# MLP-0 gates sent in eight spaced pieces, and a transpose set ahead of a query product

## The chip, the core and the metric

The kernel runs on one NeuronCore of a Trainium2 chip. A core has five engines with an instruction stream each: TensorE (PE in the profile; its weight loads are PEld), VectorE (DVE), ScalarE (ACT), GpSimd (POOL) and SyncE (SP, which here only issues DMAs). The engines meet through semaphores. The metric is the device time of one execution in microseconds (us); smaller is better.

## The reference

Two transformer layers over x of 128 sequences of 32 tokens with 128 features, each conditioned on one vector per sequence. Cut to what matters:

```
tp = silu(cond) @ Wt + bt                 # shift, scale, gate for attention and MLP of layer 0
h  = layernorm(x) * (1 + scale_msa) + shift_msa
x  = x + gate_msa * attention(h)          # 16 heads of 8
h  = layernorm(x) * (1 + scale_mlp) + shift_mlp
x  = x + gate_mlp * (gelu(h @ W1 + b1) @ W2 + b2)
h  = film(rmsnorm(x), cond)               # layer 1
x  = x + softmax(Q K^T / sqrt(128)) V @ proj_w + proj_b      # one head of 128
h  = film(rmsnorm(x), cond)
x  = x + gelu(h @ mlp_w1 + mlp_b1) @ mlp_w2 + mlp_b2
```

## The kernel before

x stays in SBUF as X, 128 partitions x 32 tiles of 128 features. The work goes in 8 groups of 4 tiles (512 tokens, NG = 8), and in four phases: attention 0, MLP 0, attention 1, MLP 1. The order on each engine is written by hand; each engine has a block with a function per step, and the steps of one phase run as a few peeled groups around a hardware loop of two groups a turn. A group's place in all phases is gg = phase * 8 + g. The normalised rows of a group (xhat) are prepared about three groups ahead of their matmuls, and modulated rows (hA, then h) two groups ahead.

How the gates come in: gate_msa and gate_mlp are computed per sequence, stored to a DRAM scratch (gates_d) and read back broadcast over the 32 tokens into the tile `gate`. The gates of attention 0 come one group at a time (L296). Those of MLP 0 come at the end of attention 0 in four DMAs of 512 KB, one for each group of 32 partitions, all 32 tiles at once (L330, semaphore gates_in[1]); POOL waits for all four before the first `add_gated` of the phase. They stand in SP's queue behind the last `spread_v` (L313), which carries the values that the last group's `weigh0` needs.

The end of attention 0 on PE: `scores0`, `scores_T`, `weigh0(7, half 0)`, `project0(6)`, `scores_T`, one chunk of MLP 0's `up(0)`, `weigh0(7, half 1)` (L1204). Then `rows_T(10)` (L1094), `up(1)` in chunks around `output_T(7)` (L1218) and `project0(7)` (L1225), `fold_qk` (L1386), `down(0)` (L1338). A chunk of `up` needs the Gelu of the group before to have read its bank (ACT L957); `output_T` needs VectorE's normalised output (L697), `project0` the copy `move_o` (ACT L949), which stands behind four Gelus on ACT.

MLP 0 turns rows without PE: VectorE transposes xhat in 32x32 blocks into xT (L602), SP stores xT to a scratch in DRAM (L339) and reads it back in four DMAs (L344) as hTs, and VectorE modulates (hA, L608). This is `exchange` on SP. On VectorE one step is xT, statistics (L565), hA, aggregation, v_sb (L585); POOL then makes rstd (L373) and shift, ACT applies them (xhat, L879), and the next xT can start.

Attention 1 on PE, in the order of its `attention1(g)`: `rows1(g)` (values, L1353), `scores1(g)` (L1363), `queries1(g + 1)` (L1345, needs h(g + 1) of POOL), `wait_values1(g - 1)` (a wait for pt1_ready, v1_moved and x_updated, which are VectorE's), `rows_T(g + 2)` (four transposes of xhat, L1094), `values1(g - 1)` (L1379). VectorE: softmax statistics (L706 to L711), `move_v1` (L730), `modulate` (hA, L594), normalisation (L716 to L723), `update` of X (L623). POOL: `scale_rows(g + 3)` (xhat, L487), `add_shift(g + 2)` (h, L386), `power1(g + 4)` (rstd, L494); in its first step also `add_gated(1, 7)` (L409, L411) of the last group of MLP 0. ACT: `sum_squares` (L1055), `exps1` (L1046), `move_q1` (L1066).

Of the kernel before, what the change touches and what calls it, by code (L numbers as in the profile page):

```python
# [22 lines left out]
D = 128  # L23
NB = 128
L = 32
# [3 lines left out]
TB = P // L  # L29
NT = NB * L // P  # L30
TG = 4
NG = NT // TG
GB = TG * TB
GN = TG * P
# [24 lines left out]
def build(nc, x, cond, weights, columns, rows, out):  # L59
    with ExitStack() as ctx:  # L60
        def sb(name, shape):
            return ctx.enter_context(nc.sbuf_tensor(name, shape, F32))

        def sem(name):
            return ctx.enter_context(nc.semaphore(name))

        gates_d = nc.dram_tensor("gates_scratch", [TB, 2, NT, D], F32, kind="Internal").ap()
# [5 lines left out]
        gate = sb("gate", [P, 2, NT, D])  # L73
# [52 lines left out]
        def group1(t, b):  # L126

            return L * ((b + 2 * (t % 2)) % TB)
# [13 lines left out]
        gates_in = [sem(f"gates_in{i}") for i in range(2)]  # L142
# [17 lines left out]
        s_ready, s_copied, pv_done = sem("s_ready"), sem("s_copied"), sem("pv_done")  # L160
# [34 lines left out]
        def exchanged(gg, phase):  # L195

            return gg - 11 if phase == 1 else gg - 20
# [4 lines left out]
        def wait(eng, s, n):  # L202

            if not isinstance(n, int) or n > 0:
                eng.wait_ge(s, n)
# [12 lines left out]
        def known(g, low, high):  # L218

            return not isinstance(g, int) or low <= g < high  # L220

        def x_group(gg):

            if isinstance(gg, int):
                g = gg % NG
                return slice(g * TG, (g + 1) * TG)
            return bass.ds(((gg) % NG) * TG, TG)
# [37 lines left out]
        def _(sp):  # L265
# [54 lines left out]
            for g in range(1, NG):  # L320
# [3 lines left out]
                if g == NG - 2:  # L324
# [1 line left out]
                    sp.wait_ge(q_ready, NG)  # L326
                    at, up0 = W_AT["Wqkv"][0], W_AT["W1_0"][0]
                    sp.dma_start(W[:, at:at + 2 * D], weights[:, up0:up0 + 2 * D]).then_inc(wup_in, 16)
            for b in range(TB):
                sp.dma_start(gate[L * b:L * (b + 1), 1, :, :].rearrange("p t d -> p (t d)"),  # L330
                             gates_d[b, 1, :, :].rearrange("t d -> (t d)").unsqueeze(0)
                             .broadcast_to([L, NT * D])).then_inc(gates_in[1], 16)

            def exchange(gg, phase):

                n, p = exchanged(gg, phase), gg % 2
                sp.wait_ge(hT_ready, gg + 1)
                wait(sp, t_loaded, 16 * TB * n)
                sp.dma_start(turned_d[p].rearrange("i s j f -> (i s) (j f)"), xT[:, p, :]).then_inc(t_stored, 16)  # L339
                sp.wait_ge(t_stored, 16 * (n + 1))  # L340
                if n > 1:
                    sp.wait_ge(hA_ready, gg - 1)
                for j in range(TB):
                    sp.dma_start(hTs[L * j:L * (j + 1), p, :].rearrange("s (i f) -> s i f", i=TB),  # L344
                                 turned_d[p, :, :, j, :].rearrange("i s f -> s i f")).then_inc(t_loaded, 16)

            for n in range(7):
                exchange(NG + 3 + n, 1)
            for g in range(NG - 1):
                if g < 5:  # L350
                    exchange(3 * NG + 3 + g, 3)
                sp.wait_ge(x_updated, 3 * NG + 2 + g)
                sp.dma_start(ov[:, x_group(g), :], X[:, x_group(g), :]).then_inc(out_done, 16)
# [8 lines left out]
        def _(pool):  # L362
# [6 lines left out]
            def power(gg, p, skipped=0):  # L369

                pool.wait_ge(v_ready, gg + 1)
                wait(pool, xhat_ready, gg - 1)
                pool.tensor_tensor(rstd[:, p, :], v_sb[:, p, :], minus_half[:, :], ALU.pow).then_inc(pool_chain, 1)  # L373
                pool.wait_ge(pool_chain, gg + 2 - skipped)
                pool.tensor_tensor(shift[:, p, :], mk[:, p, :], rstd[:, p, :], ALU.mult).then_inc(rstd_ready, 1)  # L375

            def add_shift(gg, p, phase=0, g=-1):

                pool.wait_ge(hA_ready, gg + 1)
                if phase == 0:  # L380
                    wait(pool, v0_ready, g + 1)
                elif phase == 2:
                    pool.wait_ge(s1_ready, g + 1)
                else:
                    pool.wait_ge(u_ready, NC * ((phase // 2) * NG + g + 1))
                pool.tensor_tensor(by_seq(h[:, p, :]), by_seq(hA[:, p, :]),  # L386
                                   B[:, seqs(gg)].unsqueeze(2).broadcast_to([P, GB, L]), ALU.add).then_inc(h_ready, 1)
# [16 lines left out]
            def add_gated(phase, g):  # L404

                gg = phase * NG + g
                pool.wait_ge(y_used, gg + 2)
                at = x_group(g) if isinstance(g, int) else bass.ds((gg + NG) % NG * TG, TG)
                pool.tensor_tensor(by_tile(yG[:, :]), by_tile(yG[:, :]), gate[:, phase, at, :], ALU.mult).then_inc(xg_ready, 1)  # L409
                pool.wait_ge(xg_ready, gg + 1)  # L410
                pool.tensor_tensor(X[:, at, :], X[:, at, :], by_tile(yG[:, :]), ALU.add).then_inc(x_updated, 1)  # L411
# [92 lines left out]
            def mlp(phase):  # L504
                def step(g, p):
                    gg = phase * NG + g
                    first = isinstance(g, int) and g == 0
                    if phase == 1 and first:
                        power(gg + 3, 1 - p)
                        add_shift(gg + 2, p, phase, g)  # L510
                        pool.wait_ge(gates_in[0], 16 * NG)
                        add_gated(0, 7)
                        return
                    if first:
                        add_shift(gg + 2, p, phase, g)
                    elif not (isinstance(g, int) and g == 1) and (phase == 1 or g < NG - 1):
                        add_shift(gg + 1, 1 - p, phase, g - 1)
                    if phase == 1:
                        power(gg + 3, 1 - p)
                    elif known(g, 0, 5):  # L520
                        power(gg + 3, 1 - p, NG)
                    if phase == 1:
                        if isinstance(g, int) and g == 1:
                            pool.wait_ge(gates_in[1], 16 * TB)
                        add_gated(1, g - 1)
                        if isinstance(g, int) and g == NG - 1:
                            add_shift(gg + 2, p, phase, g)
                    else:
                        keep(phase, g, p)
                return step  # L530
# [553 lines left out]
        def _(pe):  # L1084
# [4 lines left out]
            def rows_T(gg, p):  # L1089

                pe.wait_ge(xhat_ready, gg + 1)
                wait(pe, hA_ready, gg)
                for t in range(TG):
                    last = pe.transpose(hT_ps[:, P * t:P * (t + 1)], xhat[:, p, P * t:P * (t + 1)], ident[:, :])  # L1094
                last.then_inc(hT_ready, 1)
# [261 lines left out]
            def scores1(g, p):  # L1357
                pe.wait_ge(q1_moved, g + 1)
                wait(pe, p1_ready, g)
                for t in range(TG):  # L1360
                    for b in range(TB):
                        at, to = slice(P * t + L * b, P * t + L * (b + 1)), group1(t, b)
                        last = pe.matmul(bank[7][to:to + L, L * t:L * (t + 1)], Qs[:, p, at], h[:, p, at],  # L1363
                                         start=True, stop=True)
                last.then_inc(s1_ready, 1)

            def wait_values1(g):
                pe.wait_ge(pt1_ready, g + 1)
                pe.wait_ge(v1_moved, g + 1)
                if isinstance(g, int) and g == 0:  # L1370
                    pe.wait_ge(y_used, 2 * NG + 1)
                else:
                    pe.wait_ge(x_updated, 2 * NG + g + 1)
# [47 lines left out]
            def attention1(g, p):  # L1421
                first = isinstance(g, int) and g == 0
                if first:
                    pe.wait_ge(g_ready, NC * NG)
                    pe.wait_ge(wqk_copied, 1)
                    queries1(g, p)
                rows1(g, p)
                if first:
                    down(1, 7, 1)
                    rows_T(2 * NG + g + 2, p)  # L1430
                scores1(g, p)
                if known(g, 0, NG - 1):
                    queries1(g + 1, 1 - p)
                if not first:
                    wait_values1(g - 1)
                    rows_T(2 * NG + g + 2, p)
                    values1(g - 1, 1 - p)

            group_steps(pe, mlp(1), first=2)
# [48 lines left out]
```

## Time and profile before

| what | value |
|---|---|
| median of 3 runs | 254.36 us (253.97 to 254.98) |
| profiled execution, its own time | 256.31 us |
| profiled execution, span from first to last instruction | 254.4 us |
| PE, DVE, ACT, POOL busy | 233.3, 167.6, 158.7, 154.2 us |
| DMA moved | 24.32 MB |

The span is what the trace's rows add up to. The profiled execution took 1.9 us more than its span, and 1.95 us more than the median of the runs without a profile. Times in the rows are from the start of the span. The phases end near 99 (attention 0), 161 (MLP 0), 194 (attention 1) and 254 us.

### The profile page before, as it was taken

How to read it: one execution, taken by the hardware profiler on the slowest of the kernel's cores; microseconds unless marked ns; L12 is line 12 of the kernel's file. 1: busy time of each engine (PE TensorE's matmuls, PEld its weight loads, DVE VectorE, ACT ScalarE, POOL GpSimd, SP SyncE). 2: the span in 40 equal slices, each digit the busy share in tenths (PEclk: the TensorE clock that was granted, in tenths of full speed). 3: DMA queues.
4: the chain of work that ended last, by engine and by line, in shares of the span. 5: the costliest groups of instructions: out<-in, count | busy, mean ns of one | idle time of the engine just before them, and what ended most of it. 6: DMA issues, size and time to landing. Idle time of an engine off the chain costs nothing.

```text
span 254.4 us, 10119 instructions
## 1 busy us (share of the span) xinstructions
PE 233.3 (92%) x3871; PEld 174.4 (69%) x3871; DVE 167.6 (66%) x519; ACT 158.7 (62%) x396; POOL 154.2 (61%) x173
## 2 busy tenths in 40 slices
PE   5899799969999995699999999988988999999995
PEld 5676587767877863476667777856655567777775
DVE  7898797987989995245556656367879355563102
ACT  5469777856777758176444566797886575554340
POOL 4486756584775868235765567998786535553310
PEclk9999999999999999599999999999999999999999
DMA  6933434234246389033122212100000035323112
GB/s 200 327 108 95 129 114 120 92 109 129 94 129 221 106 202 206 13 96 109 46 82 82 69 56 82 41 3 6 1 3 3 0 92 159 119 94 117 41 44 82
DMA packets 25468, 24.32 MB, mean 96 GB/s; under 512 B 2656, under 2 KB 19808, under 8 KB 25312
## 3 DMA queue, kind: packets, MB, share of 16 engines
q1 hardware_dynamic: 24576, 21.70, 28.6%
q10 hardware_dynamic: 864, 2.24, 2.8%
q8 instruction: 18, 0.29, 0.5%
q14 instruction: 10, 0.08, 0.1%
HBM read 14.63 MB, written 7.73 MB: 88 GB/s over the span
## 4 chain that ended last, share of the span: by engine, by line
PE 61%; issue 9%; DVE 8%; POOL 7%; DMA 5%; SPq 5%; ACT 2%; DVEq 1%; POOLq 1%; ACTq 1%
PE y_trio L1338 15%; PE pair L1126 8%; PE bank L1126 4%; PE bank L1204 4%; PE y_trio L1126 4%; PE pair L1174 3%; PE bank L1094 3%; POOL h L386 3%; PE y_trio L1186 3%; PE bank L1345 3%; PE y_trio L1225 3%; PE bank L1154 2%; PE pair L1141 2%; POOL rstd L373 2%; DVE stats L565 2%
## 5 line engine op out<-in xcount | busy, mean ns | idle before, releaser
L1338 PEld LDWEIGHTS y_trio<-W,Kx 128*128 128x128 f32 x496 | 57.7, 192 | 6.4 <-issue 6.4
L879 ACT ACTIVATE xhat<-X,shift,rstd 128x128 f32 (+1 forms) x88 | 36.8, 483 | 37.7 <-POOL shift L375 37.7
L1338 PE MATMUL y_trio<-W,Kx 128*128 128x128 f32 x496 | 58.1, 275 | 0.0
L386 POOL TENSOR_TENSOR h<-hA,B 128x512 f32<-128x512 f32 x31 | 32.5, 1047 | 37.4 <-DVE hA L608 25.0
L373 POOL TENSOR_TENSOR rstd<-v_sb,minus_half 128x4 f32<-128x4 f32 x24 | 24.5, 1020 | 13.9 <-DVE v_sb L585 8.0
L1126 PE MATMUL pair<-h,W 128*128 128x512 f32 x62 | 29.8, 598 | 0.0
L394 POOL TENSOR_TENSOR Ss<-Sc,smax 128x512 f32<-128x512 f32 x16 | 16.8, 1050 | 19.3 <-DVE smax L637 19.1
L602 DVE STREAM_TRANSPOSE xT<-xhat 128x512 f32<-128x512 f32 x12 | 8.5, 711 | 25.5 <-ACT xhat L879 25.5
L409 POOL TENSOR_TENSOR yG<-yG,gate 128x512 f32<-128x512 f32 x16 | 20.3, 1269 | 6.9 <-DVE yG L619 5.9
L1204 PE MATMUL bank<-Vx,PT 128*32 128x36 f32 x1024 | 15.3, 202 | 9.0 <-issue 5.0
L1204 PEld LDWEIGHTS bank<-Vx,PT 128*32 128x32 f32 x1024 | 12.4, 110 | 14.3 <-issue 9.3
L411 POOL TENSOR_TENSOR X<-X,yG 128x512 f32 (+1 forms) x16 | 20.7, 1295 | 2.2 <-POOL yG L409 1.8
L1126 PEld LDWEIGHTS pair<-h,W 128*128 128x128 f32 x62 | 11.8, 195 | 13.4 <-issue 13.4
L957 ACT ACTIVATE Kx<-pair,col 128x512 f32<-128x512 f32 x32 | 20.2, 675 | 0.7 <-PE pair L1126 0.7
L565 DVE BATCH_NORM_STATS2 stats<-X 128x6 f32<-128x128 f32 (+1 forms) x96 | 20.2, 273 | 0.0
L1174 PE MATMUL y_trio<-Kx,Qs 32*32 32x128 f32 x512 | 18.5, 273 | 0.4 <-issue 0.4
L1174 PE MATMUL pair<-Kx,Qs 32*32 32x128 f32 x512 | 17.4, 271 | 0.5 <-issue 0.5
L1126 PE MATMUL bank<-h,W 128*128 128x512 f32 x30 | 16.7, 641 | 0.6 <-POOL h L386 0.6
L594 DVE TENSOR_TENSOR hA<-bank,A 128x512 f32<-128x512 f32 x19 | 12.8, 675 | 5.7 <-PE bank L1094 5.7
L627 DVE TENSOR_TENSOR X<-y_trio,xg 128x512 f32<-128x512 f32 x7 | 4.8, 692 | 17.7 <-PE y_trio L1338 17.7
L619 DVE TENSOR_TENSOR yG<-y_trio,row 128x512 f32<-128x512 f32 x16 | 10.8, 675 | 7.9 <-PE y_trio L1225 4.0
L934 ACT ACTIVATE Sc<-y_trio 128x512 f32<-128x512 f32 x16 | 9.6, 598 | 9.9 <-PE y_trio L1174 9.9
(171 smaller groups left out, 508.4 us busy)
## 6 DMA issues: line engine op xcount, KB each, us to landing
turned_scratch<-xT SPq DMA_DIRECT2D x12, 256.0 KB, 2.0
hTs<-turned_scratch SPq DMA_DIRECT2D x48, 64.0 KB, 2.0
values_scratch<-Vs SPq DMA_DIRECT2D x8, 288.0 KB, 2.2
Vx<-values_scratch SPq DMA_DIRECT2D x32, 72.0 KB
gate<-gates_scratch SPq DMA_DIRECT2D x8, 256.0 KB
gate<-gates_scratch SPq DMA_DIRECT2D x4, 512.0 KB, 8.9
out<-X SPq DMA_DIRECT2D x7, 256.0 KB, 2.3
Kx<-Ks SPq DMA_DIRECT2D x24, 64.0 KB, 1.9
```

The lines of the kernel that those rows point to most:

```text
L373: pool.tensor_tensor(rstd[:, p, :], v_sb[:, p, :], minus_half[:, :], ALU.pow).then_inc(pool_chain, 1)
L386: pool.tensor_tensor(by_seq(h[:, p, :]), by_seq(hA[:, p, :]), B[:, seqs(gg)].unsqueeze(2).broadcast_to([P, GB, L]), ALU.add).then_inc(h_re ...
L394: pool.tensor_tensor(by_seq(Ss[:, half, 1, :]), by_seq(Sc[:, :]), smax[:, 1, :].unsqueeze(2).broadcast_to([P, TB * HQ, L]), ALU.subtract). ...
L409: pool.tensor_tensor(by_tile(yG[:, :]), by_tile(yG[:, :]), gate[:, phase, at, :], ALU.mult).then_inc(xg_ready, 1)
L411: pool.tensor_tensor(X[:, at, :], X[:, at, :], by_tile(yG[:, :]), ALU.add).then_inc(x_updated, 1)
L565: last = dve.bn_stats(stats[:, t, :], X[:, x_tile(gg, t), :])
L879: last = act.activation(to, from_, ACT.Identity, bias=shift[:, p, t:t + 1], scale=rstd[:, p, t:t + 1])
L957: act.activation(gT[:, p, n, :], bank[2 + n][:, :], ACT.Gelu, bias=bias).then_inc(g_ready, 1)
L1126: last = pe.matmul(bank[2 + n][:, :], w(f"W1_{phase // 2}", n), h[:, p, :], start=True, stop=True)
L1174: last = pe.matmul(bank[4 + odd(b)][at:at + L, P * (b % TB):P * (b % TB + 1)], Qs[rows_of, p, L * b:L * (b + 1)], Kx[rows_of, p, :, L * b: ...
L1204: last = pe.matmul(to, PT[:, odd(b), from_:from_ + L], Vx[:, p, :, at_v(b, n):at_v(b, n) + VW], start=True, stop=True)
L1338: last = pe.matmul(y[t // 2][:, P * t:P * (t + 1)], gT[:, p, n, P * t:P * (t + 1)], w(f"W2_{phase // 2}", n), start=(n == 0), stop=(n == N ...
```

## The change

Gates of MLP 0: instead of four DMAs of 512 KB in a row, eight pieces of one group each, four DMAs of 64 KB (32 partitions x 512 floats) a piece. Each piece waits for the one before to have landed. Piece 0 is issued where the four stood, piece 1 after `weigh0(7, 0)` is done, piece 2 after `weigh0(7, 1)`, and pieces 3 to 7 behind the first five `exchange` calls of MLP 0. POOL waits in every step of MLP 0 for the pieces that its `add_gated` reads, not once for all.

Attention 1 on PE: `rows_T(g + 2)` and `wait_values1(g - 1)` come ahead of `queries1(g + 1)`.

```diff
-            for b in range(TB):
-                sp.dma_start(gate[L * b:L * (b + 1), 1, :, :]..., gates_d[b, 1, :, :]...).then_inc(gates_in[1], 16)
+            def spread_gates1(n):
+                wait(sp, gates_in[1], 16 * TB * n)
+                for b in range(TB):
+                    sp.dma_start(gate[L * b:L * (b + 1), 1, x_group(n), :].rearrange("p t d -> p (t d)"),
+                                 gates_d[b, 1, x_group(n), :].rearrange("t d -> (t d)").unsqueeze(0)
+                                 .broadcast_to([L, GN])).then_inc(gates_in[1], 16)
+            spread_gates1(0)
+            sp.wait_ge(pv_done, 2 * NG - 1)
+            spread_gates1(1)
+            sp.wait_ge(pv_done, 2 * NG)
+            spread_gates1(2)
...
             for n in range(7):
                 exchange(NG + 3 + n, 1)
+                if n < NG - 3:
+                    spread_gates1(n + 3)
...
-                        if isinstance(g, int) and g == 1:
-                            pool.wait_ge(gates_in[1], 16 * TB)
+                        pool.wait_ge(gates_in[1], 16 * TB * g)
                         add_gated(1, g - 1)
...
                 scores1(g, p)
+                if not first:
+                    rows_T(2 * NG + g + 2, p)
+                    wait_values1(g - 1)
                 if known(g, 0, NG - 1):
                     queries1(g + 1, 1 - p)
                 if not first:
-                    wait_values1(g - 1)
-                    rows_T(2 * NG + g + 2, p)
                     values1(g - 1, 1 - p)
```

SP's queue at the end of attention 0 and the start of MLP 0, before (L313 is the last spread of values, L330 the gates, L339 and L344 an exchange):

```order
L313 DMA Vx<-values_scratch 32x4x144 x3
L330 DMA gate<-gates_scratch 32x4096 x4
L339 DMA turned_scratch<-xT 128x512 [waits hT_ready]
L344 DMA hTs<-turned_scratch 32x4x128 [waits t_stored]
L344 DMA hTs<-turned_scratch 32x4x128 x3
L339 DMA turned_scratch<-xT 128x512 [waits t_loaded,hT_ready]
```

The same place in the changed kernel (L334 is a gate piece, L349 and L354 an exchange):

```order
L334 DMA gate<-gates_scratch 32x512 x4
L334 DMA gate<-gates_scratch 32x512 [waits gates_in1,pv_done]
L334 DMA gate<-gates_scratch 32x512 x3
L334 DMA gate<-gates_scratch 32x512 [waits gates_in1,pv_done]
L334 DMA gate<-gates_scratch 32x512 x3
L349 DMA turned_scratch<-xT 128x512 [waits hT_ready]
L354 DMA hTs<-turned_scratch 32x4x128 [waits t_stored]
L354 DMA hTs<-turned_scratch 32x4x128 x3
L334 DMA gate<-gates_scratch 32x512 [waits gates_in1]
L334 DMA gate<-gates_scratch 32x512 x3
L349 DMA turned_scratch<-xT 128x512 [waits t_loaded,hT_ready]
```

Four issues became twelve ahead of the first exchange, two of the groups behind a wait for PE, and four stand behind each of the first five exchanges.

PE in the loop of attention 1, before, one group (L1353 rows1, L1363 scores1, L1345 queries1, L1094 rows_T, L1379 values1):

```order
L1353 MATMUL pair<-wvp,h 32x129 [waits bias1_ready,v1_moved]
L1353 MATMUL pair<-wvp,h 32x129 x15
L1358 REGISTER_ALU
L1363 MATMUL y_trio<-h,Qs 32x32 [waits p1_ready,q1_moved]
L1363 MATMUL y_trio<-h,Qs 32x32 x15
L1345 MATMUL bank<-h,wqk 128x512 [waits q1_moved,h_ready]
L1373 REGISTER_ALU [waits v1_moved,pt1_ready]
L1091 REGISTER_ALU [waits x_updated]
L1094 MATMUL bank<-ident,xhat 128x128 [waits hA_ready,xhat_ready]
L1094 MATMUL bank<-ident,xhat 128x128 x3
L1379 MATMUL y_trio<-Vs,PT 32x128 x16
```

The same group in the changed kernel (L1364 rows1, L1374 scores1, L1105 rows_T, L1356 queries1, L1390 values1):

```order
L1364 MATMUL pair<-wvp,h 32x129 [waits bias1_ready,v1_moved]
L1364 MATMUL pair<-wvp,h 32x129 x15
L1369 REGISTER_ALU
L1374 MATMUL y_trio<-h,Qs 32x32 [waits p1_ready,q1_moved]
L1374 MATMUL y_trio<-h,Qs 32x32 x15
L1105 MATMUL bank<-ident,xhat 128x128 [waits hA_ready]
L1105 MATMUL bank<-ident,xhat 128x128 x3
L1384 REGISTER_ALU [waits v1_moved,pt1_ready]
L1356 MATMUL bank<-h,wqk 128x512 [waits q1_moved,h_ready,x_updated]
L1390 MATMUL y_trio<-Vs,PT 32x128 x16
```

The transposes no longer stand behind the query product and its wait for h; the query product now also stands behind the wait for x_updated.

## Rows read from the trace of the kernel before

**Rows 1.** Chain that ended last, 97 to 113 us: start us, us, what.
```profile
98.99 5.03 issue
104.02 0.57 PE bank L1204 x20
...
109.40 0.89 PE y_trio L1225 x8
...
112.23 0.13 PE bank L1387 x2
```

**Rows 2.** TensorE's waits in the whole run: us in total, times, longest.
```profile
PE bank L1204 <- issue: 5.0, 1, 5.0
```

**Rows 3.** DMA queues, 94 to 101.4 us: packets, MB, share of 16 engines.
```profile
q1 hardware_dynamic: 147, 1.57, 99.9%
```

**Rows 4.** DMA queues, 101.4 to 104 us.
```profile
q8 instruction: 1, 0.02, 3.3%
```

**Rows 5.** The page: one queue, and two issues with KB each and us to landing.
```profile
q8 instruction: 18, 0.29, 0.5%
...
hTs<-turned_scratch SPq DMA_DIRECT2D x48, 64.0 KB, 2.0
...
gate<-gates_scratch SPq DMA_DIRECT2D x4, 512.0 KB, 8.9
```

**Rows 6.** DMA engines' busy tenths, 87.3 to 89.1 us, 40 slices of 0.045 us.
```profile
DMA  0000000000087999999979799994200954000020
```

**Rows 7.** Busy by stage: PE, PEld, DVE, ACT, POOL, then TensorE's clock, DMA share, GB/s.
```profile
104.00:108.70 4.70, 4.68 (x31) 3.10 (x32) 1.47 (x3) 0.47 (x1) 1.05 (x1) 0.50 0.01 3
```

**Rows 8.** Timeline, end of attention 0: start us, us, engine, line, what.
```profile
90.86 1.82 SPq L330 DMA_DIRECT2D gate<-gates_scratch  x4
...
100.30 0.69 ACT L957 ACTIVATE Kx<-bank,col 128x512 f32<-128x512 f32 x1
...
102.03 0.70 ACT L957 ACTIVATE Kx<-y_trio,col 128x512 f32<-128x512 f32 x1
...
108.23 0.60 ACT L949 ACTIVATE OTs<-y_trio 128x512 f32<-128x512 f32 x1 [5.51 <-PE y_trio L1218]
```

**Rows 9.** Timeline, MLP 0, VectorE and SP of one step and the next.
```profile
126.09 0.71 DVE L602 STREAM_TRANSPOSE xT<-xhat 128x512 f32<-128x512 f32 x1 [2.33 <-ACT xhat L879]
...
128.86 1.73 SPq L344 DMA_DIRECT2D hTs<-turned_scratch  x4
...
133.71 0.71 DVE L602 STREAM_TRANSPOSE xT<-xhat 128x512 f32<-128x512 f32 x1 [2.84 <-ACT xhat L879]
...
135.51 0.69 DVE L608 TENSOR_TENSOR hA<-hTs,A 128x512 f32<-128x512 f32 x1 [0.34 <-DVE stats L565]
```

**Rows 10.** Timeline, attention 1, the loop of one group.
```profile
181.06 1.02 POOL L494 TENSOR_TENSOR rstd<-v_sb,minus_half 128x4 f32<-128x4 f32 x1
...
181.16 1.12 PE L1345 MATMUL bank<-h,wqk 128*128 128x512 f32 x2
...
182.12 0.60 PE L1094 MATMUL bank<-ident,xhat 128*128 128x128 f32 x4
...
182.40 1.04 POOL L487 TENSOR_TENSOR xhat<-X,rstd 128x512 f32<-128x512 f32 x1 [0.33 <-POOL rstd L494]
...
182.97 0.69 DVE L594 TENSOR_TENSOR hA<-bank,A 128x512 f32<-128x512 f32 x1 [0.53 <-PE bank L1094]
...
183.93 1.05 POOL L386 TENSOR_TENSOR h<-hA,B 128x512 f32<-128x512 f32 x1 [0.48 <-DVE hA L594]
...
185.03 1.12 PE L1345 MATMUL bank<-h,wqk 128*128 128x512 f32 x2 [0.39 <-POOL h L386]
```

**Rows 11.** Busy by stage as in rows 7, five groups of attention 1.
```profile
169.35:188.80 19.45, 17.49 (x519) 12.40 (x510) 15.91 (x46) 16.82 (x97) 16.31 (x17) 1.00 0.01 3
```

**Rows 12.** Timeline, the end of attention 1 on TensorE.
```profile
192.96 0.63 PE L1094 MATMUL bank<-ident,xhat 128*128 128x128 f32 x4 [0.67 <-issue]
...
194.11 1.12 PE L1126 MATMUL bank<-h,W 128*128 128x512 f32 x2
```

More of the change, by code:

```diff
@@ L328, in _ @@
                     sp.dma_start(W[:, at:at + 2 * D], weights[:, up0:up0 + 2 * D]).then_inc(wup_in, 16)
-            for b in range(TB):
-                sp.dma_start(gate[L * b:L * (b + 1), 1, :, :].rearrange("p t d -> p (t d)"),
-                             gates_d[b, 1, :, :].rearrange("t d -> (t d)").unsqueeze(0)
-                             .broadcast_to([L, NT * D])).then_inc(gates_in[1], 16)
+            def spread_gates1(n):
[9 more added lines that the diff above has]
+            spread_gates1(2)
             def exchange(gg, phase):
```

## The prediction

> **What bounds the kernel now.** I read the page first for where TensorE falls behind, then the chain of waits, then each place on that chain in the timeline. PE is the bound for most of the span, so what counts is where it stands still or paces along with another engine. The list of PE's waits over the whole run has one outlier: 5.0 us in a single wait that no semaphore explains ("issue") at L1204 [rows 2]. The reader is to see in the chain that it lies inside `weigh0(7, half 1)`: the step stops at 98.99, and its last 20 matmuls run at 104.02 [rows 1]. A step that stops between two of its own matmuls, with nothing to wait for, has by my reading run out of instructions.
>
> The DMA queues support that. From 94 to 101.4 us the queue that SP and its gates use fills the 16 engines to 99.9%, and no other queue moves a packet [rows 3]. Only then does one packet of the instruction queue q8 pass [rows 4], and PE goes on at 104.02. The page counts 18 such packets, 0.29 MB or 16 KB each, over the run [rows 5]; only one has a long issue wait beside it. I therefore take the stall to be a block of PE's instructions held behind the four gate DMAs of 512 KB, which were issued from 90.86 [rows 8] and took 8.9 us to land [rows 5].
>
> The stall has a tail: from 104 to 108.7 PE is busy all the time at a granted clock of 0.50, the 1.2 GHz level [rows 7], after standing still for 5 us.
>
> MLP 0 is then paced by VectorE's step: from one xT to the next is 133.71 - 126.09 = 7.62 us [rows 9], a loop through POOL and ACT. A shift of its start is handed through unchanged. In attention 1 the chain is a loop over engines: query product 181.16, transposes 182.12, hA on VectorE 182.97, h on POOL 183.93, next query product 185.03 [rows 10], 3.87 us a group. Each stands behind the one before; POOL idles 0.33 and 0.48, PE 0.39 [rows 10]. MLP 1 is PE's own again.
>
> **The change, part by part.**
>
> *The gates.* A piece is 256 KB in rows of 2 KB. The trace shows the same size in attention 0's gates, for one near 88 us: the engines are busy for about 16 slices of 0.045 us, 0.7 us [rows 6]. So with piece 0 alone in flight at 94 us the instruction block has the engines almost to itself. It needs to be in by 98.99, and I take it to be. How early it is asked for the trace doesn't say: if only late, part of the stall remains. Bounds: 5.03 saved, or nothing.
>
> What PE reaches then is limited by ACT, which did not stall. The first Gelu of MLP 0 ends at 100.30 + 0.69 = 100.99 and the fourth at 102.03 + 0.70 = 102.73 [rows 8]. `weigh0` ends near 98.99 + 0.28 (half of 0.57 [rows 1], as those 20 ran at half clock). Then PE turns rows, waits about a microsecond for the first Gelu, does one chunk and `output_T`, and ACT copies the output behind its fourth Gelu. That copy took 0.60, and from its start at 108.23 to `project0` at 109.40 are 1.17 [rows 1, 8], partly at half clock. From `project0` to the end of `fold_qk`, at full clock, are 112.36 - 109.40 = 2.96 [rows 1]. So `fold_qk` would end between 102.73 + 0.65 + 2.96 = 106.34 and 102.73 + 1.17 + 2.96 = 106.86, where it was 112.36: 5.5 to 6.0 us earlier. I take 5.8, as at full clock the handover should be near the shorter value. VectorE's first xT follows `fold_qk`, so MLP 0's loop starts 5.8 us earlier.
>
> The added work: 32 DMAs in place of 4. SP issues four in 1.82 us [rows 8], so each exchange is followed by about 1.8 us of issuing. An exchange's reads end their issue at 128.86 + 1.73 = 130.59 [rows 9]; with four more SP is free at 132.4, before the next xT ends at 134.42. The reads land about 2.0 after issue [rows 5], 132.6, and hA starts at 135.51 for another reason (VectorE's own statistics [rows 9]): 2.9 us of cover, as the pieces stand behind the reads. If that cover went, every microsecond of delay would count five times. The waits for PE in SP's queue (pieces 1 and 2) hold back the first exchange alone, whose xT comes after both. POOL's wait is for a piece issued three steps before. I cost all of this at nothing, as rows 9 show SP with time to spare. The Trainium skill speaks for larger transfers: DMA: Bandwidth & Descriptors, section Bandwidth, asks to batch DMAs to 1 MiB or more, and a piece is a quarter of that in four DMAs. By it the 28 further issues, at 1.82 / 4 = 0.46 us, would cost 12.7 us if they stood on the path (259.1 in place of 246.4); the rows put them beside it.
>
> *The turned order in attention 1.* The four transposes no longer wait for h. The loop above is cut: hA of two groups ahead can start once VectorE has done its softmax statistics and `move_v1`, and h is ready well before its query product. What is left is each engine's own work. Over five groups from 169.35 to 188.80, 3.89 a group, PE is busy 17.49, ACT 16.82, POOL 16.31, VectorE 15.91 us [rows 11]: 3.50, 3.36, 3.26 and 3.18 a group. POOL's contains about 1 us of `add_gated`, so it has 3.07 to do in a later group and one pause of 0.33 between rstd and xhat that its own dependence makes [rows 10], 3.4 in all. PE's busy time includes modelled ends that overlap. So the group goes to between 3.4 and, if another wait is as long as the old one, 3.89. I take 3.5, PE's row: 5 x 0.39 = 1.95 us. Added to that, the last transposes, at 192.96 after an issue wait of 0.67 behind `wait_values1` [rows 12], now run inside that wait; the MLP product at 194.11 then gains up to their 0.55, of which I take 0.25, as it also waits for the last `move_v1`. Sum 2.2, bounds 0 and 5 x 0.49 + 0.55 = 3.0.
>
> The new wait: the query product now stands behind x_updated, VectorE's last instruction of the group before. If VectorE is late, the query product is, and behind it the values, the next scores and ACT's copy. With VectorE busy 3.18 of 3.5 there is about 0.3 of cover.
>
> **The sum.** Against the profiled execution: span 254.4 - 5.8 - 2.2 = 246.4, its own time 256.31 - 8.0 = 248.3. Runs without a profile have a median of 254.36, 1.95 below the profiled time; taking the same 8.0 off gives 246.4. MLP 1 has nothing to lose or win.
>
> **The rivals.**
>
> *The block comes late all the same* (part of the stall stays). For it: when the block is asked for is not in the trace, and pieces 1 and 2 are issued just around 96 and 99. Against it: 17 other packets of that queue passed with no such wait beside them [rows 2, 5]. A stall of 1 to 3 us gives, as ACT's wait of one microsecond hides part of it, 247.2 to 249.5. 0.14.
>
> *The turn brings nothing*, because VectorE's update or POOL takes the loop's place at 3.85 us or so: 254.4 - 5.8 = 248.6, with up to 1 us less, 247.6. For it: four engines lie within 0.3 of each other, so small delays chain. Against: the old loop ran through all of them in series. 0.14.
>
> *The stall isn't the gates' doing.* After a loop the next block might be asked for only when PE gets there; it would then take 5 us with idle DMA engines too. For it: the packet passes 2.4 us after PE stops. Against: the gate queue held the engines at 99.9% until just then [rows 3, 4]. Then the stall and its clock stay, 254.4 - 2.2 = 252.2. 0.10. The Trainium skill has a rule that would lead there: in DMA: Bandwidth & Descriptors, section Queues, rings and completion order, each DMA engine goes round-robin between the queues that have work, a packet at a time, so that a fetch would wait for one packet of the gates and not for all. The trace does not agree, if the fetch was asked for before 98.99: no packet but q1's passed between 94 and 101.4 us.
>
> *Slower:* the pieces hold the exchanges. Place: SP's queue in MLP 0, where turned rows of the next group stand behind a piece. If a piece landed like the present gate DMAs, 8.9 us [rows 5], the store and the reads behind it would come up to 6.9 late, less the cover of 2.9 [rows 5, 9], 4.0 for each of five exchanges: 254.4 - 8.0 + 20 = 266. It decides against the change from a landing of about 2.0 + 2.9 + 1.6 = 6.5 us on (five times 1.6 are the 8.0). Against it: 0.7 us of engine time a piece [rows 6], and 512 KB times four stood in one row then. 0.05.
>
> **How the numbers follow.** The forecast, both parts working, has 0.54, with its own range of 245.4 to 247.6. The rest above adds to 0.43, and 0.03 is for what I have not thought of. Predicted is 246.4. The range reaches down to the lower bounds of both parts (254.4 - 6.0 - 3.0 = 245.4, less 0.4 for the spread of runs) and up over the two middle rivals: 245.0 to 249.6; outside lie the stall that stays, the slower case and a little more. About 0.5%, 1.3 us, is what a measurement can tell from no change. Faster holds the forecast and the first three rivals, 0.92; no change 0.03; slower 0.05.
>
> **What would show it.** In the changed profile PE should have no issue wait above 1 us at `weigh0`, and no slice at half clock near 100 us; the q8 packet should pass before 99 us; `fold_qk` should end near 106.5. MLP 0's xT should stay 7.6 apart, and hA should still follow the statistics. In attention 1 query products should be 3.5 apart, with POOL or PE without idle time. The prediction is wrong if the stall stays with the engines idle, if hA waits for the reads of an exchange, or if the query product waits for VectorE's update each group.

## The result, and the profile after

The changed kernel takes 246.2 us (median of 4 runs, 246.01 to 246.78); the kernel before, beside it, took 254.67 (4 runs, 253.97 to 256.05). The ratio is 0.9665, with a 95% interval of 0.962 to 0.971. The profiled execution took 246.01 us, its span is 244.2. One run of the kernel before in the first job of experiments, of 258.14 us, was in a slower state of the chip and is not counted below. In the changed kernel's lines `weigh0` is L1215, `up` L1137, `project0` L1236, `fold_qk` L1397 and L1398, xT L613, hA L619, a gate piece L334, and in attention 1 `rows_T` L1105, `queries1` L1356, `rows1` L1364, `scores1` L1374, `values1` L1390.

The page's clock row of the changed kernel has no slice below 9; the stretch at 0.50 [rows 7] is gone:

```profile
PEclk9999999999999999999999999999999999999999
```

Of TensorE's waits between 85 and 130 us (us in total, times, longest), the issue wait [rows 2] has gone, and the longest one left is for the first Gelu of MLP 0:

```profile
PE bank L1137 <- ACT Kx L968: 1.4, 1, 1.4
```

The DMA queues of the changed kernel say why. From 89 to 93.7 us only the queue of SP moves data, with piece 0 in it; then, from 93.7 to 93.8, one packet of the instruction queue starts with nothing beside it:

```profile
q1 hardware_dynamic: 717, 0.58, 42.5%
```
```profile
q8 instruction: 1, 0.02, 65.8%
```

The packet starts at 93.76. Before, it had to wait until 101.4 [rows 3, 4].

The chain of the changed kernel at the end of attention 0 (start us, us, what) is now ACT's Gelus, the copy of the output and PE's run from `project0` to `fold_qk`; the issue wait of 5.03 [rows 1] is not in it:

```profile
97.07 1.28 ACT L968
98.37 0.70 ACT Kx L968
...
101.59 0.98 PE y_trio L1236 x8
...
104.52 0.13 PE bank L1398 x2
104.67 0.29 DVE wqk L817
...
105.03 0.62 DVE xT L613
```

In the timeline of the same stretch the fourth Gelu ends at 100.09 + 0.70 = 100.79, and the copy starts at 100.77:

```profile
100.09 0.70 ACT L968 ACTIVATE Kx<-y_trio,col 128x512 f32<-128x512 f32 x1
100.77 0.60 ACT L960 ACTIVATE OTs<-y_trio 128x512 f32<-128x512 f32 x1
```

In attention 1 the chain is PE alone: one group of it, and the query product that opens the next. In the row by stage (PE, PEld, DVE, ACT, POOL, clock, DMA share, GB/s) of the five groups from 162.30 to 179.75, PE is busy 17.14 of 17.45 us, where it was 17.49 of 19.45 [rows 11]:

```profile
172.43 0.59 PE bank L1105 x4
173.01 0.86 PE bank L1356 x2
173.87 0.60 PE y_trio L1390 x32
174.47 1.02 PE pair L1364 x32
175.49 0.31 PE y_trio L1374 x29
175.80 0.59 PE bank L1105 x4
176.38 0.86 PE bank L1356 x2
```
```profile
162.30:179.75 17.45, 17.14 (x511) 11.88 (x511) 15.93 (x45) 16.17 (x92) 16.12 (x17) 1.00 0.01 3
```

To see where the 10.2 us between the two spans come from, I cut both traces at the same five events. Two rows more are needed for it, the last turned hA of MLP 0, in the trace of before and in that of after,

```profile
161.72 0.69 DVE L608 TENSOR_TENSOR hA<-hTs,A 128x512 f32<-128x512 f32 x1 [1.50 <-DMA hTs<-turned_scratch]
```
```profile
153.99 0.69 DVE L619 TENSOR_TENSOR hA<-hTs,A 128x512 f32<-128x512 f32 x1 [1.49 <-DMA hTs<-turned_scratch]
```

and the first product of MLP 1, at 194.11 before [rows 12] and here after:

```profile
183.94 1.13 PE L1137 MATMUL bank<-h,W 128*128 128x512 f32 x2 [0.23 <-DVE Vs L741]
```

| from | to | before | after | gain |
|---|---|---|---|---|
| start | end of the fourth Gelu | 102.73 [rows 8] | 100.79 | 1.94 |
| fourth Gelu | end of `fold_qk` | 112.36 - 102.73 = 9.63 | 104.65 - 100.79 = 3.86 | 5.77 |
| `fold_qk` | last turned hA | 161.72 - 112.36 = 49.36 | 153.99 - 104.65 = 49.34 | 0.02 |
| last turned hA | first product of MLP 1 | 194.11 - 161.72 = 32.39 | 183.94 - 153.99 = 29.95 | 2.44 |
| MLP 1 | end of the span | 254.4 - 194.11 = 60.29 | 244.2 - 183.94 = 60.26 | 0.03 |

The second and the fourth row are the change: 8.2 us. The first is not: the first gate DMA, with which the change begins, was issued at 90.86 before [rows 8] and at 89.00 after, so 1.86 of the 1.94 were there already. It lies in attention 0, where the two executions waited differently for the same DMA, the spread of the keys. TensorE's waits up to 92 us, before and after:

```profile
PE bank L1204 <- DMA Kx<-Ks: 2.1, 2, 1.5
```
```profile
PE bank L1215 <- DMA Kx<-Ks: 0.4, 1, 0.4
```

The profiled execution of before was 1.6 us above its median here (256.31 against 254.67), so I take it to have had more of these waits than its other runs, which left no trace. Two later traces with the same attention 0 bear that out: they issue the first gate DMA at 89.45 and 89.67, with 0.7 and 1.4 us of such waits. That is how I read that the spans are 10.2 apart and the medians 8.5.

### The profile page after: what moved, and what is told of

Its sections match the earlier page's. It is cut to its first block, busy times and chain, and to the rows that moved or that the text cites. A ratio compares the mean times of both kernels' runs of the same rounds, so it can differ in the third digit from the quotient of the medians.

```text
span 244.2 us, 10157 instructions
## 1 busy us (share of the span) xinstructions
PE 231.7 (95%) x3871; PEld 173.1 (71%) x3871; DVE 167.5 (69%) x519; ACT 158.7 (65%) x396; POOL 153.9 (63%) x173
## 4 chain that ended last, share of the span: by engine, by line
PE 63%; DVE 8%; issue 8%; ACT 8%; POOL 5%; DMA 3%; SPq 2%; ACTq 1%; DVEq 1%; POOLq 0%
PE y_trio L1349 11%; PE pair L1137 6%; PE bank L1215 4%; PE pair L1185 4%; ACT xhat L890 3%; PE bank L1137 3%; PE y_trio L1197 3%; PE y_trio L1137 3%; PE y_trio L1236 3%; POOL rstd L385 3%; PE bank L1105 3%; PE pair L1152 3%; PE bank L1144 3%; PE pair L1364 3%; DVE stats L576 2%
## 5 line engine op out<-in xcount | busy, mean ns | idle before, releaser
L1137 PE MATMUL pair<-h,W 128*128 128x512 f32 x62 | 29.4, 592 | 0.0
L613 DVE STREAM_TRANSPOSE xT<-xhat 128x512 f32<-128x512 f32 x12 | 8.5, 711 | 26.3 <-ACT xhat L890 26.3
L1137 PEld LDWEIGHTS pair<-h,W 128*128 128x128 f32 x62 | 11.5, 190 | 13.4 <-issue 13.4
L1137 PE MATMUL bank<-h,W 128*128 128x512 f32 x30 | 15.9, 613 | 2.3 <-ACT Kx L968 1.4
L1215 PEld LDWEIGHTS bank<-Vx,PT 128*32 128x32 f32 x1024 | 12.1, 109 | 6.9 <-issue 3.0
L1215 PE MATMUL bank<-Vx,PT 128*32 128x36 f32 x1024 | 14.9, 200 | 1.7 <-DVE Ss L656 0.9
L1137 PE MATMUL y_trio<-h,W 128*128 128x512 f32 x30 | 15.3, 592 | 0.0
L968 ACT ACTIVATE Kx<-bank,col 128x512 f32<-128x512 f32 x16 | 10.8, 672 | 6.8 <-PE bank L1137 6.8
```

Source lines behind the costliest of these rows:

```text
L968: act.activation(gT[:, p, n, :], bank[2 + n][:, :], ACT.Gelu, bias=bias).then_inc(g_ready, 1)
L1137: last = pe.matmul(bank[2 + n][:, :], w(f"W1_{phase // 2}", n), h[:, p, :], start=True, stop=True)
L1215: last = pe.matmul(to, PT[:, odd(b), from_:from_ + L], Vx[:, p, :, at_v(b, n):at_v(b, n) + VW], start=True, stop=True)
```

## The experiments

Each job ran the kernel before beside the others; its medians were 254.75 for the first four kernels (12 runs), 254.96 for the next three and 254.39 for the last three (11 runs each).

**The gates alone, and the turned order alone.** The first kernel has the gate pieces with attention 1 as it was, the second the turned order with the four old gate DMAs.

```diff
                 scores1(g, p)
+                if not first:
+                    rows_T(2 * NG + g + 2, p)
+                    wait_values1(g - 1)
                 if known(g, 0, NG - 1):
                     queries1(g + 1, 1 - p)
                 if not first:
-                    wait_values1(g - 1)
-                    rows_T(2 * NG + g + 2, p)
                     values1(g - 1, 1 - p)
```

> The kernel before with the gate pieces alone; the order of attention 1 stays. Held theory (PE's instruction block waits behind the gate DMAs): no issue wait above 1 us at weigh0, no half clock near 100 us, fold_qk about 5.8 us earlier, time 254.5 - 5.8 = 248.7. Late-request theory (the block is asked for only when PE runs out): the 5 us stall stays, 254.5.

> The kernel before with rows_T and wait_values1 ahead of queries1 alone; the four gate DMAs stay. Turn theory: query products 3.5 us apart in place of 3.89, gain 2.2 to 2.4, time 252.2; the 5 us stall stays in its place. Rival (another engine takes the loop's place at once): 3.8 apart, 254.

Measured: the gates alone 248.63 us (248.26 to 249.39, ratio 0.9744, 0.969 to 0.9799), the order alone 251.84 (251.3 to 252.16, ratio 0.9863, 0.9811 to 0.9916). With the gates alone no issue wait is left, and the query products still wait for POOL's h (us in total, times, longest):

```profile
PE bank L1356 <- POOL h L398: 1.4, 3, 0.7
```

With the order alone the stall and the slice at half clock stay. Its chain (start us, us, what):

```profile
96.61 0.54 PE bank L1204 x40
97.15 5.31 issue
102.46 0.58 PE bank L1204 x20
```

So each part brings its own gain, 6.1 and 2.9 us; together they make 9.0 against 8.5 measured for both, which the spreads of the runs allow. The rivals in which one part brings nothing fall.

**What holds the block: the size of a packet, or what is queued?** The next kernel leaves the gates in the old place and without spacing, but in eight DMAs of 256 KB with rows of 2 KB, the row of a piece. The one after it keeps four DMAs of 512 KB with rows of 16 KB, but sends each only when the one before has landed, and the second and third also only after the halves of `weigh0(7)`.

```diff
+                for a in range(2):
+                    sp.dma_start(gate[...].rearrange("p (n a t) d -> p a n (t d)", a=2, t=TG)[:, a], ...
```
```diff
             for b in range(TB):
+                if b in (1, 2):
+                    sp.wait_ge(pv_done, 2 * NG - 2 + b)
+                wait(sp, gates_in[1], 16 * b)
                 sp.dma_start(gate[L * b:L * (b + 1), 1, :, :]...
```

> The kernel before; the same 2 MB of gates at the same place in one row without waits, but in rows of 2 KB (eight DMAs of 256 KB that take every second group) in place of 16 KB. Theory that the amount queued holds the block: the queue is still full to about 100 us, the stall stays at 3 to 5 us, time 252 to 254.5. Theory that the size of a packet holds it: the block passes between small packets, no issue wait above 1 us, time 248.7. Late request: 254.5 with the engines idle before the block passes.

> The kernel before; the four DMAs of 512 KB with rows of 16 KB, each after the one before has landed, the second and third also after weigh0(7, 0) and weigh0(7, 1). Amount theory: when the block is asked for, near 94 us, only 512 KB are queued, so the stall is under 1 us, 248.7, up to 2 more if the first exchange waits for the last of them. Packet theory: the block still waits for packets of 1.3 us each, a stall of 1 to 3 us, 250 to 252. Late request: 254.5.

Measured: 254.65 us (253.82 to 255.88, 10 runs, ratio 0.9993, 0.9967 to 1.0018) and 249.34 (248.64 to 251.01, ratio 0.9791, 0.9725 to 0.9857). With small rows the stall stays:

```profile
PE bank L1205 <- issue: 4.7, 1, 4.7
```

From 89 to 99.5 us only SP's queue moves packets, though they are now 1568; from 99.5 to 102 the instruction packet passes:

```profile
q1 hardware_dynamic: 1568, 2.15, 101.5%
```
```profile
q1 hardware_dynamic: 194, 0.34, 69.4%
q8 instruction: 1, 0.02, 3.5%
```

With the spaced large loads there is no issue wait, and from 93.9 to 94.0 the packet of q8 starts alone. So it is the amount queued at one time that counts: cutting it into small rows without spacing does not help. What 512 KB still in flight would do the spaced run does not show, as its first load had been moved by then. Nor is a block that is asked for late in any case the cause: then the spaced loads would have left the stall. One detail differs from my first reading: in the small-row run 0.34 of the 2 MB was still to be moved when the block passed, so it waited for most of the queue, not until it was empty.

**Other data in the gates' place.** The changed kernel, with 2 MB or 1 MB of the weights loaded behind the first gate piece into a buffer that nobody reads.

```diff
             spread_gates1(0)
+            for b in range(4):                        # 2 in the second kernel
+                sp.dma_start(spare[L * b:L * (b + 1), :], weights[L * b:L * (b + 1), 0:4096]).then_inc(spare_in, 16)
             sp.wait_ge(pv_done, 2 * NG - 1)
```

> The changed kernel, with 2 MB of other data (four DMAs of 512 KB, rows of 16 KB, out of the weights into a buffer that nobody reads) put on SP's queue right behind the first gate piece. Nothing waits for them until the end. If the amount that is queued ahead of TensorE's instruction block is what holds it, the stall comes back without any change to the gates: 2.25 MB at the old rate of 2 MB in 7.4 us empty the queue near 100.4 us, the q8 packet passes behind that, PE waits 4 to 5 us in weigh0 and the clock falls afterwards: 250 to 252 us. If it was something in the gate load itself (its source, its broadcast, PE or GpSimd waiting for gates), the time stays at 246 to 247 and PE shows no issue wait there.

> The same with 1 MB of other data (two DMAs of 512 KB). If the wait is as long as the queue in front, 1.25 MB empty it near 96.7 us and the packet ends near 98.1, against PE running dry near 97.1: an issue wait of about 1 us, much of it inside the wait for the first Gelu that is there anyway, so 246.2 to 247.0 us. If any large transfer makes the block late by a fixed amount, the wait is as long as with 2 MB and the time 250 to 252.

Measured: 251.93 us (250.05 to 252.69, ratio 0.9872, 0.9816 to 0.9929) with 2 MB, 248.43 (247.12 to 249.39, ratio 0.9751, 0.9694 to 0.9807) with 1 MB. TensorE's waits with 2 MB and with 1 MB:

```profile
PE bank L1219 <- issue: 5.2, 1, 5.2
```
```profile
PE bank L1219 <- issue: 2.6, 1, 2.6
```

The stall is back without a gate being touched, and half the data make half of it. The expectation for 1 MB missed: I had said about 1 us of wait, and 246.2 to 247.0 us. The packet came when expected (its trace runs 1.5 us later from attention 0 on, and the packet ends at 98.40 + 1.36 = 99.76, against 98.1 + 1.5), but PE goes on only at 101.08, 1.3 us later. The same step is 1.5 us with 2 MB (101.21 to 102.69) and 1.2 before (102.81 to 104.02). I had left it out. The rate that both expectations use, 2 MB in 7.4 us, is also too high: in these 7.4 us the queue moved 1.57 MB [rows 3].

The traces of all these runs can be set side by side, counted from a fixed place in PE's program, the start of `weigh0(7, half 0)`, here before and in the changed kernel:

```profile
95.08 0.77 PE L1204 MATMUL bank<-Vx,PT 128*32 128x36 f32 x64
```
```profile
93.13 0.77 PE L1215 MATMUL bank<-Vx,PT 128*32 128x36 f32 x64
```

The second column is what was put on SP's queue from the first gate DMA on, up to the next load that waits; a part of it had moved by the time the block was asked for.

| run | queued | packet starts after `weigh0(7, 0)` | PE's issue wait |
|---|---|---|---|
| changed kernel | 0.25 MB | 93.76 - 93.13 = 0.63 us | none |
| spaced 512 KB | 0.5 MB | 93.97 - 93.34 = 0.63 | none |
| with 1 MB of weights | 1.25 MB | 98.40 - 94.55 = 3.85 | 2.6 |
| small rows | 2.0 MB | 99.55 - 93.74 = 5.81 | 4.7 |
| order alone | 2.0 MB | 99.89 - 93.24 = 6.65 | 5.3 |
| before | 2.0 MB | 101.42 - 95.08 = 6.34 | 5.0 |
| with 2 MB of weights | 2.25 MB | 99.84 - 93.51 = 6.33 | 5.2 |

In all seven traces without the stall, those of the kernels below too, the packet starts 0.57 to 0.69 us after `weigh0(7, half 0)`. Counted from the first gate DMA it is 4.4 to 4.8 us, so the packet goes with PE's place in its program and not with the gates. In the runs with the stall it is 3.2 to 6.0 us later than the 0.63, and each stall is as long as that, less 0.5 to 0.7 us: that is all the slack there is between the fetch and PE running dry.

**The large loads, spaced, with the turned order.** Is cutting the gates into 32 DMAs worth something by itself?

> The four spaced 512 KB gate loads of 16 KB rows together with the turned order. If only the amount in front of the instruction block counts, this is as fast as the changed kernel with its 32 small loads: 246.2 +- 0.5 us. If small pieces have a worth of their own (the runs with the gates alone were 248.63 and 249.34, with intervals that overlap), it is 246.7 to 247.2.

> The changed kernel once more, beside the other two on the same chip: 246.2 +- 0.4 us. It is the yardstick for them.

Measured on the same chip: 246.8 us (245.93 to 248.82, 6 runs) against 246.37 for the changed kernel again (245.76 to 246.75, 6 runs). The medians lie 0.4 apart and the ranges overlap; whether small pieces are worth a few tenths stays open. Nearly all of the gain is the spacing.

**`fold_qk` in the wait that is left.** In the changed kernel PE stands still for 1.4 us before the first Gelu, and VectorE's first xT waits behind the copies of `fold_qk`'s result until 105.03. Here `fold_qk` moves into PE's wait, and the copies ahead of `update(0, 7)`.

```diff
                         modulate(gg + 2, p)
-                        update(0, 7, 1)
                         dve.wait_ge(wqk_ready, 1)
...
+                        update(0, 7, 1)
                         return
...
                         rows_T(NG + 2, 0)
+                        fold_qk()
                         up(1, 1, 1, (0,))
...
-                    else:
-                        fold_qk()
```

> The changed kernel, with fold_qk moved ahead of the wait for the first Gelu, where PE stands still for 1.4 us, and VectorE's two copies of its result moved ahead of update(0,7). My theory: the gates' gain ended at fold_qk because VectorE's first xT waits behind its copies until 105.03, though xT's input is there at 102.90 and VectorE is free at 103.30. So xT starts about 1.7 us earlier; GpSimd is busy until 106.07 and starts the next power 1.35 earlier; the loop of 7.6 us hands that through: about 244.9 us (244.5 to 245.3). Rival: the chain through the Gelus, down and GpSimd's update sets the pace of MLP 0 at that point all the same, and the time stays at 246.2 +- 0.4.

> fold_qk and its copies early, once more, beside the changed kernel on the same chip. Its trace had xT 1.7 us earlier and the MLP loop 1.0 us earlier, counted from the issue of the first gate piece, but its median was only 0.2 below. If the trace is right, the median is 0.8 to 1.2 below the changed kernel's in this job; if the loop gave the time back, 0 to 0.4.

Measured: 245.97 us (244.75 to 246.36, 6 runs, ratio to before 0.9647, 0.9606 to 0.9688), and in the second job 245.55 (245.02 to 246.84, 6 runs, ratio 0.966, 0.9619 to 0.9701) beside 246.37. The first result, 0.2 below the changed kernel, was short of what I expected; its profiled execution had 2.9 us of waits for the keys' spread in attention 0, against 0.4, which says nothing of its other five runs. In the second job both traces issue the first gate piece at the same time (89.44 for the changed kernel, 89.47 for this one), and the first turned hA of MLP 0, here in the same order, is 1.07 us earlier:

```profile
113.02 0.69 DVE L619 TENSOR_TENSOR hA<-hTs,A 128x512 f32<-128x512 f32 x1 [0.34 <-DVE stats L576]
```
```profile
111.95 0.69 DVE L619 TENSOR_TENSOR hA<-hTs,A 128x512 f32<-128x512 f32 x1 [0.34 <-DVE stats L576]
```

The spans are 244.6 and 243.6. Over both jobs the means are 245.69 (12 runs) and 246.31 (10 runs of the changed kernel), 0.6 apart with a standard error of 0.2 from their spreads. It is a little faster than both kernels: the traces say 1.0 us, the runs 0.6 +- 0.4.

## Why the prediction held, point by point

- *The stall is an instruction block held behind the gates.* Shown. The stall follows the amount that is queued and not the gates as such: 2 MB of weights bring it back, spaced loads of both sizes tried take it away. What was taken without proof, that the block is asked for early enough, held by a small margin: in the changed kernel it starts at 93.76 with the queue idle, and the table leaves 0.5 to 0.7 us of slack. The rivals that the block comes late all the same, or that the stall isn't the gates' doing, fall.
- *Round-robin.* By the rule that I set beside this rival (the Trainium skill, DMA: Bandwidth & Descriptors, section Queues, rings and completion order) the block would have waited for one packet of the gates. With a packet of one row, as the trace counts them, no run here agrees: with rows of 2 KB as with 16 KB the packet of q8 started 5.2 to 6.0 us later than with an idle queue. But the section puts a packet at some 9 to 17 descriptors, 64 at most. By an estimate from the small-row run (2.15 MB in 10.5 us over 16 engines), its delay of 5.2 us is about 32 rows of one engine: more than the usual count if a row is a descriptor, but under that ceiling. So the runs do not decide against the rule with packets that large.
- *5.8 us for the gates.* 5.77 from the fourth Gelu to the end of `fold_qk`. The handover from the copy's start to `project0` was 101.59 - 100.77 = 0.82, between the 0.65 and 1.17 of the bounds, and `project0` to `fold_qk` 3.06 in place of 2.96. ACT sets this place, as forecast, with a wait of 1.4 us for its first Gelu where I had written about one.
- *The half clock behind the stall.* It went with the stall, as taken.
- *28 more DMAs at nothing.* MLP 0 from `fold_qk` to its last hA is 49.34 in place of 49.36, and hA still follows the statistics in the first four steps, as before. SP ends a piece's issue at 130.55 + 1.82 = 132.37, and the next store goes at 134.30:

```profile
128.76 1.74 SPq L354 DMA_DIRECT2D hTs<-turned_scratch  x4
130.55 1.82 SPq L334 DMA_DIRECT2D gate<-gates_scratch  x4
134.30 0.34 SPq L349 DMA_DIRECT2D turned_scratch<-xT  x1
```

  A piece lands in 2.1 us, far from the 6.5 at which the slower rival began. On this queue, with time to spare, the issues cost nothing. The rule of the Trainium skill on large transfers (DMA: Bandwidth & Descriptors, section Bandwidth) speaks against such pieces; the 12.7 us that the prediction set beside it, for issues on the path, did not show here.
- *2.2 us for the turned order.* 2.44. Five groups gave (188.80 - 169.35) - (179.75 - 162.30) = 2.00, forecast 1.95, at 3.49 a group and by PE's own work, as taken. The rest is best cut at products whose place the change leaves alone, the scores of the second and of the last group, in the trace of before and in that of after:

```profile
168.96 0.46 PE L1363 MATMUL y_trio<-h,Qs 128*32 128x32 f32 x32 [0.68 <-ACT Qs L1066]
191.80 0.49 PE L1363 MATMUL y_trio<-h,Qs 128*32 128x32 f32 x32
```
```profile
161.25 0.46 PE L1374 MATMUL y_trio<-h,Qs 128*32 128x32 f32 x32 [0.69 <-ACT Qs L1077]
182.04 0.49 PE L1374 MATMUL y_trio<-h,Qs 128*32 128x32 f32 x32
```

  From the last hA of MLP 0 to the first of them it is 7.24 before and 7.26 after, between them 22.84 and 20.79, so 2.05 for six turns, and from the last scores to MLP 1 2.31 and 1.90, so 0.41 where I had 0.25. That last term is the one mis-sized, by 0.16. The two runs with one part each show the same: 22.82 and 2.31 with the gates alone, 20.80 and 1.89 with the order alone.
- *The new wait for x_updated.* No wait of TensorE for VectorE stands at the query products. TensorE's waits from 162 to 184 us are these three, none above 0.2:

```profile
PE bank L1137 <- DVE Vs L741: 0.2, 1, 0.2
PE bank L1356 <- issue: 0.2, 1, 0.2
PE pair L1364 <- issue: 0.2, 1, 0.2
```

- *The profiled time.* The median, forecast at 246.4, was 246.2; the profiled execution, forecast at a span of 246.4 and 248.3, came out at 244.2 and 246.01. The step that failed is carrying the profiled run's surplus of 1.95 over: by the rows above it was a matter of waits in attention 0 in that one execution, and the next did not have it.

## What to carry to other kernels

An issue wait between two instructions of the same step, with a bulk load on the DMA queues at that time, is to be read as missing instructions: look at the instruction queue's packets next to the wait. Spread a bulk load that is not urgent over the time until it is needed, so that little of it is queued when an engine asks for its next instructions; splitting it without spacing did nothing here. In a loop through several engines, put what feeds the other engines ahead of what waits for them, and count the loop's first and last turns apart from its period.

## What was not expected

The clock: with 1 MB of weights PE stood still for 2.6 us and was granted 1.00 from 101 to 104 us right after; with 2 MB it stood still for 5.2 and got 0.50, the 1.2 GHz level, for the next 4.3. The rows by stage of the two kernels:

```profile
101.00:104.00 3.00, 2.92 (x32) 1.74 (x32) 1.38 (x3) 1.85 (x5) 1.98 (x3) 1.00 0.21 72
```
```profile
102.70:107.00 4.30, 4.30 (x31) 3.08 (x32) 1.48 (x3) 0.09 (x1) 1.05 (x1) 0.50 0.21 55
```

So the first MB cost less than the second: 248.43 - 246.2 = 2.2 us against 251.93 - 248.43 = 3.5. In the traces, from the first gate DMA to the end of the span, it is 244.2 - 89.00 = 155.2 in the changed kernel, 247.0 - 90.51 = 156.5 with 1 MB and 250.9 - 89.57 = 161.3 with 2 MB, so 1.3 and 4.8. I read it so: about 1.3 of the first stall hides in the wait of 1.4 for the first Gelu, which the trace with 1 MB no longer has, and the second MB brings the half clock too.

The block is asked for just in time. Runtime: NRT & Kernel Launch in the Trainium skill, section Instruction fetch mechanics, says that an engine fetches the next block of 16 KB while it runs the present one. The 16 KB agree with the rows (18 packets of 0.29 MB); how little time that leaves is the table's: 0.5 to 0.7 us before PE stands still.

What stays open: which of the 16 DMA engines carries the block, and why it waits for most of a queue whose rows are small. The records here don't name the engine of a packet.
